# Attention scores in four 32-row groups, with the mask and the maximum on VectorE

**Trace summary.** The page is one execution under the profiler, slowest core; times in us unless marked ns, Lnnn a source line. Parts: engine busy times, 40 slices in busy tenths (PEclk is TensorE's granted clock), DMA queues, the critical chain, the costliest instruction groups (busy, mean ns, idle before and its releaser), DMA issues.

```text
span 646.5 us, 17199 instructions
## 1 busy us (share of the span) xinstructions
PE 570.0 (88%) x3994; PEld 462.4 (72%) x3995; DVE 364.9 (56%) x751; ACT 344.4 (53%) x902; POOL 304.5 (47%) x340
## 2 busy tenths in 40 slices
PE   4899999999999305899999999979999979999980
PEld 3577777777776205788888888858888858888860
DVE  5888888888886696434435353363443443334350
ACT  3798888888887300643746544532734523424340
POOL 6355445445420633562758665463663753233222
PEclk9999999999999756999999999979999979999995
DMA  7621231231211033251345362152252121121111
GB/s 214 196 81 46 79 98 48 81 97 49 65 41 33 24 90 135 78 163 25 115 130 169 83 219 41 36 200 33 81 154 41 16 33 20 29 33 25 25 18 23
DMA packets 39092, 51.20 MB, mean 79 GB/s; under 512 B 5568, under 2 KB 33728, under 8 KB 39072
## 3 DMA queue, kind: packets, MB, share of 16 engines
q1 hardware_dynamic: 31584, 40.59, 20.2%
q0 software_dynamic: 7488, 10.39, 9.8%
HBM read 41.32 MB, written 9.64 MB: 79 GB/s over the span
## 4 chain that ended last, share of the span: by engine, by line
PE 85%; DVE 7%; issue 4%; DMA 1%; ACT 1%; POOL 1%; POOLq 0%; DVEq 0%; ACTq 0%
PE ps L1307 32%; PE ps L1321 11%; PE ps L1152 8%; PE ps L1323 5%; PE ps L1114 5%; PE ps L1365 5%; PE ps L1169 4%; PE ps L1139 4%; PE ps L1133 3%; PE ps L1191 2%; PE ps L1183 2%; PE ps L1284 1%; DMA out_dram<-y_out,add_row 1%; PE ps L1205 1%; DVE row_hot L1010 1%
## 5 line engine op out<-in xcount | busy, mean ns | idle before, releaser
L1307 PE MATMUL ps<-wts,xT 128*128 x896 | 219.0, 401 | 4.8 <-issue 2.8
L1307 PEld LDWEIGHTS ps<-wts,xT 128*128 128x128 f32 x896 | 169.1, 192 | 39.9 <-issue 5.9
L1079 DVE TENSOR_TENSOR hidden<-ps,gated 128x512 f32<-128x512 f32 x78 | 53.0, 690 | 112.1 <-PE ps L1307 76.1
L1321 PE MATMUL ps<-wts,hT 128*128 x298 | 109.9, 409 | 4.4 <-DVE hT L1094 4.4
L649 ACT ACTIVATE probs<-ps,neg_max 128x192 f32<-128x192 f32 x256 | 104.5, 431 | 10.7 <-DVE neg_max L806 10.5
L526 POOL TENSOR_TENSOR wts<-raw,wts 128x2048 f32 (+1 forms) x17 | 85.4, 5030 | 23.7 <-ACT wts L693 15.3
L1323 PE MATMUL ps<-wts,hT 128*128 x298 | 83.6, 280 | 0.0
L577 POOL DMA_INDIRECT out_dram<-y_out,add_row x39 | 62.0, 1590 | 36.4 <-POOL add_row L574 36.4
L737 ACT ACTIVATE gated<-ps 128x512 f32<-128x512 f32 x78 | 45.9, 597 | 55.3 <-PE ps L1307 54.3
L1321 PEld LDWEIGHTS ps<-wts,hT 128*128 128x128 f32 x298 | 56.1, 188 | 16.9 <-issue 5.2
L806 DVE TENSOR_REDUCE neg_max<-ps 128x4 f32<-128x768 f32 x64 | 60.9, 952 | 9.4 <-PE ps L1139 9.3
(11 more groups left out here) (159 smaller groups left out, 851.2 us busy)
## 6 DMA issues: line engine op xcount, KB each, us to landing
raw<-in_L_ffn_W_dram SPq DMA_DIRECT2D x24, 1024.0 KB, 5.3
v_in<-in_ctx_dram SPq DMA_DIRECT2D x16, 256.0 KB, 3.9
k_in<-in_ctx_dram SPq DMA_DIRECT2D x16, 128.0 KB, 2.1
x_in<-in_x_dram SPq DMA_DIRECT2D x16, 128.0 KB, 2.1
x_res<-in_x_dram SPq DMA_DIRECT2D x16, 128.0 KB, 2.1
out_dram<-x SPq DMA_DIRECT2D x16, 128.0 KB, 1.7
xn_rows_dram<-xn SPq DMA_DIRECT2D x16, 128.0 KB, 1.8
xg<-xn_rows_dram,gather_row POOLq DMA_INDIRECT x39, 2.9
```

What stands on the lines that cost most here:

```text
L1079: dve.tensor_tensor(hidden[:, HALF * a:HALF * a + HALF], ps_h[:, 1, a, :], gated[:, HALF * a:HALF * a + HALF], ALU.mult).then_inc(S["hidde ...
L1307: ins = pe.matmul(ps_h[:, m, a, :], xT[n][:, x_part, c, :], w[:, part, c, HALF * a:HALF * a + HALF], start=first or not whole, stop=last)
L1321: pe.matmul(ps_out[:, :], hT[n][:, 0, c, :], w[:, c, :, :].rearrange("p a n -> p (a n)"), start=(c == cs[0]), stop=False)
```

**Timings so far.**

| | |
|---|---|
| time before, median of 3 | 652.56 us (651.63 to 652.73) |
| the profiled execution's own time | 648.31 us |
| its span | 646.5 us |
| busy over the span: PE, DVE, ACT, POOL | 570.0, 364.9, 344.4, 304.5 us |
| busy in 35 to 115 us, of 80: PE, DVE, ACT, POOL | 79.78, 67.14, 67.99, 37.96 us |
| the same in 260 to 646 us, of 386 (experts) | 357.43, 160.84, 170.47, 190.43 us |
[...]

**Computes.**

```python
q = layernorm(x); k = v = ctx                      # split in 16 heads of 16
scores = einsum('bhqd,bhkd->bhqk', q, k) / 4
scores = where(|key - query| > 64, -inf, scores)   # window
y = einsum('bhqk,bhkd->bhqd', softmax(scores), v)
x = x + y @ W_proj.T + b_proj
n = layernorm(x); top 2 of n @ Wg, weights by softmax
x = x + sum over the two experts of weight * ((silu(n @ W1[e]) * (n @ W3[e])) @ W2[e])
```

**Patch.**

- Scores are plain fp32 products of 32 rows (two heads' channels, with the queries of one of them masked to zero), four row groups, two steps' eight products at once. The rounded parts, their transposes and the mask product on TensorE go.
- Keys and queries are turned as they are: four rounds of two transposes for an item instead of eight rounds of four. The turned queries are copied and multiplied by two 0/1 columns on GpSimd (`split_q`).
- VectorE adds the mask and takes the maximum in one `tensor_tensor_reduce` for each head (four for a step instead of one reduction) and writes the masked scores to SBUF; the exponentials read them there.
- Scores now have one buffer of two steps: the next pair waits for the maxima of the whole pair before.
- Spreading the values over the two key halves, and both normalisations inside the loop, move from VectorE to GpSimd. Rows of the projection weight are permuted once.
- Banks of PSUM and lags of the tail tasks are laid out anew; loads follow.

```diff
@@ VectorE
             def maxes(i, s):
-                g, n = s % 2, i * SPT + s
-                dve.wait_ge(S["scores_done"], times(n + 1))
-                dve.tensor_reduce(neg_max[g][:, :].rearrange("p (e r) -> p e r", e=2),
-                                  ps_s[:, g, :, 0:2 * SPAN].rearrange("p e (r c) -> p e r c", r=2),
-                                  AX.X, ALU.max, negate=True).then_inc(S["max_done"], 1)
+                g, n, q = s % 2, i * SPT + s, (s // 4) % 2
+                dve.wait_ge(S["scores_done"], times(i * (SPT // 2) + s // 2 + 1))
+                dve.wait_ge(S["exp_done"], times(n - 1))
                 dve.nop().then_inc(S["dve_waited"], 1)
+                for a in range(4):
+                    ins = dve.tensor_tensor_reduce(
+                        out=masked[g][:, a, :], in0=ps[:, a, 2 * P * g:2 * P * g + SPAN],
+                        in1=mask[:, q, :], scale=-1.0, scalar=3e38, op0=ALU.add, op1=ALU.min,
+                        accum_out=neg_max[g][:, a:a + 1])
+                ins.then_inc(S["max_done"], 1)
...
             def step(i, s):
-                if s % 2 == 0:
-                    prep(dve, i, s, lambda b, k, u: copy_parts_T(b, k - 1, u))
                 if i is not None:
                     maxes(i, s)
-                lag_task(dve, i, s, 2, probs_turned_apart if s <= 6 else probs_turned)
-
-                for lag, task in ((2, copy_rsum_T), (10, copy_logits), (7, copy_xn_T), (4, norm_y), (5, residual)):
+                lag_task(dve, i, s, 2, copy_ptB)
+                for lag, task in ((3, copy_rsum_T), (11, copy_logits), (8, copy_xn_T), (5, norm_y), (6, residual),
+                                  (2, invert_sums), (6, stats2)):
                     if last_of_tile(s, lag):
                         lag_task(dve, i, s, lag, task)
...
+                if s % 8 in (4, 6):
+                    next_item(dve, i, s, lambda b, k, u: copy_round(b, (k - 4) // 2))
+                if s % 8 in (2, 3):
+                    next_item(dve, i, s, lambda b, k, u: stats1(b, k - 2))
@@ TensorE
             def scores(i, s):
...
-                pe.wait_ge(S["exp_done"], times(n - 1))
...
+                pe.wait_ge(S["max_done"], times(n))
...
                 for par in range(2):
-                    pe.matmul(ps_s[:, g, par, 0:2 * SPAN], ident_bf[:, :],
-                              mask[:, q, :].unsqueeze(1).broadcast_to([P, 2, SPAN]), start=True, stop=False)
-                for r in range(2):
-                    pair = 2 * (s % 4) + r
-                    for par in range(2):
-                        rows = slice(64 * par, 64 * par + 64)
-                        ins = pe.matmul(ps_s[:, g, par, SPAN * r:SPAN * r + SPAN],
-                                        qT[u][rows, pair, P * q:P * q + P],
-                                        kT[u][rows, pair, WIN * q:WIN * q + SPAN], start=False, stop=(r == 1))
+                    for a in range(4):
+                        rows = slice(32 * a, 32 * a + 32)
+                        ins = pe.matmul(ps[:, a, 2 * P * par:2 * P * par + SPAN],
+                                        qT[u][rows, par, c, P * q:P * q + P],
+                                        kT[u][rows, c, WIN * q:WIN * q + SPAN], start=True, stop=True)
                 ins.then_inc(S["scores_done"], 1)
...
             def step(i, s):
-                if i is not None:
+                if i is not None and s % 2 == 0:
                     scores(i, s)
+                if s % 4 == 0:
+                    TAIL[0](i, s)
+                if s % 2 == 1:
+                    next_item(pe, i, s, lambda b, k, u: rounds_copied(b, k // 2 + 1))
+                    lag_task(pe, i, s, 4, values)
                 lag_task(pe, i, s, 2, prob_transposes)
...
-                if s % 2 == 0:
-                    lag_task(pe, i, s, 3, values)
...
-                prep(pe, i, s, lambda b, k, u: parts_round(b, k, u, lambda: bank_free(b, k)))
+                        rounds_copied(b, k // 2)
+                        turn_round(b, k // 2)
+                    next_item(pe, i, s, round_task)
@@ ScalarE
             def exps(i, s):
                 g, w = s % 2, (s // 4) % 2
                 n = i * SPT + s
                 act.wait_ge(S["max_done"], times(n + 1))
+                act.wait_ge(S["ptrans_done"], times(n - 1))
...
-                for par in range(2):
-                    for r in range(2):
-                        h = 2 * (2 * (s % 4) + r) + par
-                        ins = act.activation(
-                            probs[g][:, r, :, par, :],
-                            ps_s[:, g, par, SPAN * r:SPAN * r + SPAN].rearrange("p (j c) -> p j c", j=3),
-                            ACT.Exp, bias=neg_max[g][:, 2 * par + r:2 * par + r + 1],
-                            accum_out=sums[w][:, h:h + 1])
+                for a in range(4):
+                    h = head_place(s, a)
+                    ins = act.activation(probs[g][:, a // 2, :, a % 2, :],
+                                         masked[g][:, a, :].rearrange("p (j c) -> p j c", j=3),
+                                         ACT.Exp, scale=-1.0, bias=neg_max[g][:, a:a + 1],
+                                         accum_out=sums[w][:, h:h + 1])
                 ins.then_inc(S["exp_done"], 1)
@@ GpSimd
-            def hi_parts(b, m):
...
-            def lo_parts(b, m, u):
...
+            def split_q(b, q, u):
+
+                pool.wait_ge(S["q_copied"], times(b * 2 + q + 1))
+                pool.nop().then_inc(S["pool_waited"], 1)
+                for par in range(2):
+                    ins = pool.tensor_scalar(qT[u][:, par, :, P * q:P * q + P], q_raw[q][:, :, :],
+                                             half_of[:, par:par + 1], None, ALU.mult)
+                ins.then_inc(S["q_split"], 1)
```

More of the change, by code:

```diff
@@ L28 @@
 PAD_T = 8
-ATTENTION_CONSTS = 7
+ATTENTION_CONSTS = 4
 EPS = 1e-5
@@ L75, in attention_and_experts @@
         w_nat = sb("w_nat", [P, NC, D], F32)
+        w_perm = sb("w_perm", [P, NC, D], F32)
+        half_of = sb("half_of", [P, 2], F32)
+        key_half = sb("key_half", [P, 2], F32)
         w_T = sb("w_T", [P, NC, D], F32)
@@ L104, in attention_and_experts @@
         q_ln = [sb(f"q_ln{q}", [P, D], F32) for q in range(2)]
[L105 to L108, removed]
+        kT = [sb(f"kT{u}", [P, NC, T], F32) for u in range(2)]
+        q_raw = [sb(f"q_raw{m}", [P, NC, P], F32) for m in range(2)]
+        qT = [sb(f"qT{u}", [P, 2, NC, T], F32) for u in range(2)]
+        masked = [sb(f"masked{g}", [P, 4, SPAN], F32) for g in range(2)]
         neg_max = [sb(f"neg_max{g}", [P, 4], F32) for g in range(2)]
@@ L271, in attention_and_experts, with tiles_by, head_place, next_item @@
         DEPTH = 11
-        def prep(eng, i, s, task, late=0):
+        def tiles_by(i, s, lag):
             if i is None:
[L278 to L291, removed]
+                return min((NIT - 1) * 4 + (s - lag + 1) // 4, N_TILE)
+            return i * 4 + (s - lag + 1) // 4
+        def head_place(s, g):
+            c, par = (s % 4) // 2, s % 2
+            return c * 8 + (2 * (g // 2) + par) * 2 + g % 2
+        def next_item(eng, i, s, task):
             if i is None:
@@ L323, in load_v @@
                         .then_inc(L["v_in"], 16)
-            for m in range(4):
-                load_item(0, m)
+            for m in range(2):
+                load_x(0, m)
+                load_k(0, m)
             load_v(0)
@@ L331, in _ @@
             sp.dma_start(wg_s[:, :, :], wg.rearrange("(c p) e -> p c e", p=P)).then_inc(L["weights_in"], 16)
-            for m in range(3):
-                load_item(1, m)
+            for m in range(2):
+                load_k(1, m)
+                load_x(1, m)
             w_dram = [w1.rearrange("e (c p) f -> e p c f", p=P), w3.rearrange("e (c p) f -> e p c f", p=P),
@@ L360, in step @@
                     u, k = s // 8, s % 8
-                    if k in (2, 4, 6):
+                    if k in (1, 3, 5, 6, 7):
                         with sp.If(i < NIT - 1):
[L363 to L372, removed]
+                            b = within(i * 2 + (u + 2), u + 2, B - 2 + u)
+                            if k < 5:
+                                load_k(b, k // 2)
+                            elif k < 7:
+                                load_x(b, k - 5)
+                            else:
+                                load_v(b)
                     if s % 4 == 3:
@@ L406, in _ @@
             pool.memset(ident[:, :], 0.0).then_inc(S["pool_link"], 1)
-            pool.memset(ident_bf[:, :], 0.0).then_inc(S["pool_link"], 1)
             pool.memset(mask[:, :, :], 0.0).then_inc(S["pool_link"], 1)
             pool.memset(neg_half[:, :], -0.5).then_inc(S["pool_link"], 1)
[L410 to L413, removed]
+            pool.wait_ge(S["pool_link"], times(3))
+            pool.affine_select(out=ident[:, :], in_=ident[:, :], compare_op=ALU.not_equal, fill=1.0, base=0,
```

(112 more changed lines are left out.)

225 lines of the change are left out of this document (86 added, 139 removed).

**Predicted.** The prediction took VectorE to bound the attention loop at 2.9 us a step against 3.1: 64 steps gain 0.2 us each, 13 us, the shorter start 2 us, routing and experts stay, giving 638 us, range 615 to 664.

**After the run.** The kernel now needs 3.1% more time.

The changed kernel takes 670.96 us (median of 4 runs, 667.54 to 675.81) against 652.1 us (median of 4); the ratio is 1.031, with a 95% interval of 1.023 to 1.039. It is slower by 3.1%. The profiled execution has a span of 668.7 us, 22.2 us more than the 646.5 us before.

What follows compares the result with a forecast made beforehand.

Steps and rivals of the forecast that it cites:

- What TensorE saves: Attention loop: TensorE loses 1.31 us a step of old work, gains new transposes and scores, then needs 2.3 to 2.7 us.
- its two estimates: New score products on TensorE: at most 0.8 us a step, about 0.35 if the four row groups overlap.
- VectorE becomes the limit: Attention loop: VectorE's 2.6 us a step gain 0.8, lose 0.58 and gain 0.1, giving 2.9 us.
- Four reductions with their accumulator: VectorE, each step: 0.36 us each and 0.08 for the accumulator, 1.76 us, 0.8 more than the old maximum.
- The step before: Attention loop before the change: 63 maxima in 195 us, so 3.1 us a step.
- Waits are small: Attention loop: small waits, because VectorE has other copies to do while the next pair of scores is made; no size given.
- strongest way to the other side: Attention loop: reduce with accumulator costs 0.55 us or more, or VectorE stands still for single-buffered scores; slower had chance 0.29.
- the bad case: Attention loop: costlier reductions or VectorE standing still for each pair of scores; a step of 3.3 us, 665 us in all.
- The start: Before the attention loop: a shorter start, gaining 2 us.

**Why the prediction was wrong.**

It forecast 638 us, a gain of 14; the kernel takes 671, 3.1% more than before, and outside the range of 615 to 664.

**The main cause.** The loop of attention grew from 185.0 to 206.4 us by two things, which were taken away one at a time and together. First, TensorE's list lets it wait for the copy of freshly turned keys and queries before it writes the value products into the same PSUM bank: 0.8 to 2.1 us, four times for each item of eight steps, about 30 of 160 us of loop. With the turning moved one step later, so that the copies have time, the loop took 191.9 us and the kernel 1.015 of the time before. Second, VectorE stands still for 3.9 to 5.8 us at each of the three returns of its loop, 13.9 us in all, with no engine to wait for. With its loop written out the loop took 193.3 us and the kernel 1.020. With both, the loop took 176.2 us and the kernel 0.986 (0.980 to 0.992), which is faster than before. Nothing of the loss is left over, but it is a gain of 9 us and not of 14.

**What TensorE saves: right.** The prediction had it need 2.3 to 2.7 us a step, in a step of 3.1 by its count. In the changed kernel it is busy for 153.2 of the 206.4 us of the loop, 2.4 us for each of 64 steps, and in the run without the two waits 147.6 us, 2.3 a step. The eight new products for two steps are 16 instructions of 0.32 us each that take 0.93 us together, 0.47 us a step, so that the four row groups overlap; its two estimates were 0.35 and 0.8 us a step, and the lower one was the nearer.

**"VectorE becomes the limit": wrong, and the term was mis-sized.** Four reductions with their accumulator were put at 1.76 us a step. A reduction shows 0.352 us and the read of the accumulator 0.082, but the next one starts 0.28 us after the one before, so that four take 1.2 us. VectorE's busy time in the loop fell from 153.4 to 142.3 us; the step of 2.9 us that was computed for it is 2.2. ScalarE, which the sum left out, has more: 156.3 us, 2.4 us a step. By this error alone the kernel would have been faster than forecast.

**The step before was mis-sized too.** The prediction divided 195 us by 63 maxima and got 3.1 us, but the 195 us hold more than the loop: from the first to the last maximum it is 185.0 us, 2.94 us a step. Its own 2.9 us for the new step is then a gain of about 3 us in the loop and not of 13. In the run without the two waits a step takes 2.80 us; that this comes near 2.9 is luck, since VectorE works for 2.2 us of it and waits for the rest. TensorE's largest wait that is left, 9.4 of 160 us, is for the copied probabilities before the value products.

**"Waits are small": the step that failed.** It added up each engine's work, took the largest sum as the time of a step, and looked for waits only between the maxima and the next pair of scores. That wait was half of its strongest way to the other side. It is 4.7 us of TensorE's idle time in 160 us of loop, and 4.1 us of VectorE's; the waits before the value products are 31.7 us. With the turning moved one step later other waits took the place of a part of them only: the loop fell by 14.5 us. Their price was to be read in the diff: an unconditional order in TensorE's list (copy of the round, then values, then the turning of probabilities), with the copy of the queries at the end of VectorE's step, behind 1.2 us of reductions and 0.8 us of other work. The code keeps the value products out of one half of the bank while another engine copies the other half out; whether they could be written then was not shown, since no run dropped the wait, it was only moved. That the time of 665 us for the bad case came near the measured one is luck: its reasons were others.

**Code was not in the sum at all.** The loop of VectorE went from about 328 to 405 instructions in the program, of which the traces show 276 and 365 carried out in a turn. The instruction queue moved 28 packets in place of 12, five of them in each later turn, and 13 when the loop was moved by a dozen instructions; then both stops at each return (2.7 to 2.9 us, and 1.2 to 2.9 us) were gone and the loop was 11.2 us shorter. The stops come at the branch back and go without it: with the loop written out it took 193.3 us in place of 206.4. No rule for where they come was found: the changed kernel's loop, moved by 90 jumped-over instructions, still stopped for 2.7 to 2.8 us, and the loop of the kernel before did not stop, neither moved by 40 nor made 406 instructions long. What makes one place stop and another not stays open.

**The rest.** The start is 4.5 us shorter where 2 were forecast. Router and tables take 4.3 us more; one operation of VectorE there (`choice<-cand,first`) took 4.15 us, 3.9 more than its 0.29 before, and it does so also in the runs without the waits. Its cause stays open. The granted clock of TensorE in 35 to 115 us was 1.00 before, 0.94 in the changed kernel and 1.00 again in the run without both waits, where it was 0.94 in 115 to 195 us; over the whole loop it was 1.00, 0.94 and 0.97. For the same work TensorE was busy for 153.2 us in the changed kernel and 147.6 without the waits, 5.6 us less. What lowers the clock was not shown.

**What to carry to other kernels.**

When a change takes work from the engine that sets the pace, the next limit need not be the second busiest engine: follow one round of the in-order lists through every engine, above all where a PSUM bank is handed over, and give each copy a full step before its bank is needed. After each change to a loop look at its return: idle time ended by nothing (2.7 to 2.9 us here), with packets of the instruction queue at the same time (five in a turn), went when the loop was written out, and so it did with a shift by a dozen instructions. And divide a loop's time by its steps from its first to its last one, or the time before is already wrong.

**What the runs showed of the hardware.**

- Reductions with an accumulator overlap their reads: 0.352 and 0.082 us long, one pair every 0.28 us (128 x 192 fp32 from PSUM with a bf16 mask).
- Eight fp32 products of 32 rows and 192 columns in four row groups are 16 instructions; at a granted clock of 1.00 they show 0.32 us each and take 0.93 us together.
- Stops with packets in the instruction queue at the return of a VectorE loop: 2.7 to 2.9 us, and 1.2 to 2.9 us more a few instructions later; moving the loop by 12 jumped-over instructions removed both and the packets, by 90 only the second stop, with the packets still there. With the loop written out there was one packet every 21 to 26 us and no such stop in the loop.
- A 128 x 256 `tensor_scalar` takes 1.22 us on GpSimd; VectorE had done the same normalisation in 0.40.
